# Zeroing mostly off GpSimd, one product with C of four on GpSimd, and padded k by sequence

**Trace summary.** How to read it: one execution, slowest core, us unless ns; L and a number is a source line. 1 busy time by engine, 2 the same in 40 slices (tenths; PEclk the granted TensorE clock), 3 DMA queues, 4 the chain that set the end, 5 groups by cost and what they waited for, 6 DMA issues and landing times.

```text
span 561.5 us, 7343 instructions; the slowest of 8 cores (554.1 to 561.5 us)
## 1 busy us (share of the span) xinstructions
PE 429.5 (77%) x2456; PEld 278.4 (50%) x2456; DVE 403.0 (72%) x909; ACT 282.1 (50%) x572; POOL 146.2 (26%) x81
## 2 busy tenths in 40 slices
PE   0577798788689888999996546758676858988893
PEld 0133465556346556698873112223222346877783
DVE  6889843525775451255675799999998887898994
ACT  0033255555154546636446574534444134989793
POOL 7600300103130010010103347647566010112215
PEclk9999899999789999999997558877969797999997
DMA  5044700002022000000003396289484000000001
GB/s 124 4 105 129 223 2 1 2 11 48 0 63 69 2 1 2 1 1 2 0 1 67 95 202 117 77 110 230 105 115 92 0 1 1 1 1 1 2 0 37
DMA packets 17284, 28.70 MB, mean 51 GB/s; under 512 B 1544, under 2 KB 5920, under 8 KB 17120
## 3 DMA queue, kind: packets, MB, share of 16 engines
q1 hardware_dynamic: 17248, 28.25, 23.5%
HBM read 24.31 MB, written 0.66 MB: 44 GB/s over the span
## 4 chain that ended last, share of the span: by engine, by line
PE 44%; DVE 23%; issue 16%; ACT 10%; DMA 3%; POOL 3%; POOLq 0%; DVEq 0%; SPq 0%; ACTq 0%
DVE sb_mx L1013 5%; PE ps_wide L673 3%; PE ps_am L691 3%; DVE ps_wide L1190 3%; PE ps_bb L776 3%; PE ps_am L776 3%; ACT sb_tmp L1472 3%; DVE sb_stack L1200 2%; PE ps_wide L840 2%; PE ps_wide L603 2%; DMA sb_stack<-bc_scratch 2%; PE ps_wide L675 2%; PE ps_wide L842 2%; PE ps_bb L867 2%; PE ps_wide L841 2%
## 5 line engine op out<-in xcount | busy, mean ns | idle before, releaser
L819 PE MATMUL ps_wide<-sb_stack,sb_first 128*128 128x512 f32 x128 | 79.9, 767 | 36.8 <-DVE sb_stack L1200 36.7
L1723 POOL TENSOR_TENSOR sb_stack<-sb_stack 128x1024 f32<-128x1024 f32 x32 | 74.5, 2349 | 58.7 <-DVE sb_stack L1208 23.1
L819 PEld LDWEIGHTS ps_wide<-sb_stack,sb_first 128*128 128x128 f32 x128 | 28.6, 241 | 85.4 <-DVE sb_stack L1200 61.6
L1472 ACT ACTIVATE sb_tmp<-ps_wide 128x384 f32<-128x384 f32 x92 | 42.9, 491 | 32.3 <-PE ps_wide L677 18.0
L673 PE MATMUL ps_wide<-sb_masks 128*128 128x256 bf16 x128 | 37.3, 291 | 12.1 <-ACT sb_tmp L1472 8.4
L1566 ACT ACTIVATE ps_am<-sb_tmp,sb_rest 128x255 f32<-128x255 f32 x64 | 27.6, 466 | 36.6 <-DVE ps_wide L1190 36.5
L1013 DVE TENSOR_REDUCE sb_mx<-ps_wide 128x2 f32<-128x512 f32 (+1 forms) x48 | 30.9, 684 | 18.3 <-PE ps_wide L650 18.1
L1712 POOL TENSOR_TENSOR sb_rstd<-sb_ve,sb_minus_half 128x4 f32<-128x4 f32 (+1 forms) x10 | 13.0, 1296 | 116.5 <-DVE sb_ve L1306 92.5
L1190 DVE TENSOR_TENSOR_SCAN ps_wide<-ps_am,sb_stack 128x512 f32<-128x512 f32 x32 | 38.4, 1217 | 6.5 <-POOL sb_stack L1723 6.0
L1683 POOL TENSOR_TENSOR sb_turned<-sb_turned,sb_stack 128x512 f32<-128x512 f32 x16 | 20.5, 1288 | 78.7 <-ACT sb_stack L1610 78.7
L1566 ACT ACTIVATE ps_bb<-sb_tmp,sb_rest 128x255 f32<-128x255 f32 x64 | 27.5, 463 | 25.8 <-DVE ps_wide L1190 25.7
(11 more groups left out here) (234 smaller groups left out, 1169.0 us busy)
## 6 DMA issues: line engine op xcount, KB each, us to landing
sb_stack<-bc_scratch SPq DMA_DIRECT2D x32, 256.0 KB, 7.5
sb_res<-bc_scratch SPq DMA_DIRECT2D x16, 256.0 KB, 6.0
sb_tmp<-bc_scratch SPq DMA_DIRECT2D x16, 256.0 KB, 7.6
sb_k_masked<-sb_tmp SPq DMA_DIRECT2D x16, 192.0 KB
sb_gu_raw<-in_gate_up SPq DMA_DIRECT2D x2, 1024.0 KB, 11.6
sb_w_raw<-in_w SPq DMA_DIRECT2D x1, 1024.0 KB, 8.7
sb_attn<-in_attn SPq DMA_DIRECT2D x1, 704.5 KB, 7.5
sb_rest<-in_rest SPq DMA_DIRECT2D x1, 524.5 KB, 5.9
```

Source lines behind the costliest of these rows:

```text
L819: mm(my.wide.buf(("y", chunks[c][0])), ident[:, :], my.hsr.buf(use), start=False, stop=(use[1:] == (NCH - 1, 1)), skip_group_check=True).t ...
L1472: A(my.pr.buf(use), my.wide.buf(use)[:, 0:PROB], ACT.Exp, scale=SCALE).then_inc(my.wide.sem_free(use), 1)
L1723: G(my.dbr.buf(use).rearrange("p (j d t) -> p j d t", j=2, d=ND), my.brow[:, c % ROW_BUFS, :, :].unsqueeze(2).to_broadcast([P, 2, ND, S]), ...
```

**Starting point.**

| | us |
|---|---|
| median of 3 runs | 564.79 (563.45 to 565.41) |
| profiled execution | 563.5, span 561.5 |
| TensorE busy | 429.5 (77%) |
| VectorE busy | 403.0 (72%) |
| ScalarE busy | 282.1 (50%) |
| GpSimd busy | 146.2 (26%) |

**Reference program.**

```python
score = jnp.einsum('bhqd,bhkd->bhqk', q, k) / math.sqrt(HEAD_DIM)     # 16 heads of 8
...
dA = jnp.exp(dt[..., None] * A)                                       # 256 channels x 16 states
dBu = dt[..., None] * Bm[:, :, None, :] * u[..., None]
def step(h, e):
    da, dbu, c = e
    h = da * h + dbu
    y = jnp.einsum('bdn,bn->bd', h, c)
    return (h, y)
```

**Patch.** Each pair's four zeroed parts are now spread: for pair 0 two on GpSimd, one on VectorE, one on ScalarE; for pair 1 three on ScalarE and one on VectorE, all early. In odd chunks the second state is scanned into an SBUF buffer of its own and GpSimd multiplies it by C, with a semaphore of its own (`pool_times`). The rows of k come in 8 transfers, those of the first sequence first, each sequence with its own semaphore. The strings of the order are new ones on all engines.

```diff
+def by_pool(use):
+
+    return use[1] % 2 == 1 and use[2] == 1
...
-    slots = [("zero", 0), ("norm",), ("zero", 1), ("x_turn",), ("zero", 2), ("zero", 3)]
+    slots = [("norm",), ("x_turn",), ("ones",)]
...
     "tensor": (
-        "1000001010100111010100011000001001010101000101001011100100110101010011010010101010101011010100010100"
...
-        "10101010101010101101010000111"
+        "0001011001000010100000101010101010010101001011001000100100101000101010100110111011011011011010101101"
...
+        "11111110000000000101110"
...
+    def times_done(self, use):
+
+        mine = by_pool(use)
+        done = sum(by_pool(u) == mine for u in STATES[:STATES.index(use) + 1])
+        return (self.pool_times.sem if mine else self.hsr.full), done
...
+        self.pool_states = [stack[:, (2 + b) * T:(3 + b) * T] for b in range(2)]
+        self.pool_times = signal("pool_times")
...
-                for j in range(4):
-                    rows = slice(j * BLOCK, (j + 1) * BLOCK)
-                    sp.dma_start(my.ks_f[rows, :].rearrange("p (g j t) -> p g j t", g=HG, t=T)[:, :, j, :],
-                                 my.k_groups[rows, :, :]).then_inc(my.masked.sem, 16)
+                for s in range(NSEQ):
+                    for j in range(4):
+                        rows, cols = slice(j * BLOCK, (j + 1) * BLOCK), slice(s * S, (s + 1) * S)
+                        sp.dma_start(my.ks_f[rows, :].rearrange("p (g j t) -> p g j t", g=HG, t=T)[:, :, j, cols],
+                                     my.k_groups[rows, :, cols]).then_inc(my.masked[s].sem, 16)
...
-                    sp.wait_ge(*my.hsr.filled((*chunks[c - ROW_BUFS], 1)))
+                    for j in range(2):
+                        sp.wait_ge(*my.times_done((*chunks[c - ROW_BUFS], j)))
...
-                    pe.wait_ge(*my.masked.at(16 * 4 * (a + 1)))
                     pe.wait_ge(*my.ones_in.at(16 * H))
+                if g == 0:
+                    pe.wait_ge(*my.masked[s].at(16 * 4 * (a + 1)))
...
-                if (c, j) != (0, 0):
-                    dve.wait_ge(my.hsr.full, 2 * c + j)
-                V.tensor_tensor_scan(my.state, my.dar.buf(use), my.dbr.buf(chunks[c])[:, j * T:(j + 1) * T], 0.0,
+                if by_pool(use):
+                    if c >= 4:
+                        dve.wait_ge(*my.times_done((*chunks[c - 4], 1)))
+                elif (c, j) != (0, 0):
+                    before = STATES.index(use) - 1
+                    dve.wait_ge(*my.times_done(STATES[before - by_pool(STATES[before])]))
+                to = my.pool_states[c // 2 % 2] if by_pool(use) else my.state
+                V.tensor_tensor_scan(to, my.dar.buf(use), my.dbr.buf(chunks[c])[:, j * T:(j + 1) * T], 0.0,
                                      ALU.mult, ALU.add).then_inc(my.dar.sem_free(use), 1)
...
+            def zero(my, n):
+
+                cols = slice(n * 16 * T // ZEROS, (n + 1) * 16 * T // ZEROS)
+                V.memset(my.ks_f[:, cols], 0.0).then_inc(my.zeroed.sem, 1)
...
             def times_slot(my, c, j):
-                times_c(my, c, j)
+                if not by_pool((*chunks[c], j)):
+                    times_c(my, c, j)
...
+            def zero(my, n):
+
+                A(my.ks[:, n * H // ZEROS:(n + 1) * H // ZEROS, :],
+                  nothing[:, :].unsqueeze(1).to_broadcast([P, H // ZEROS, T]), ACT.Copy).then_inc(my.zeroed.sem, 1)
...
+            act.wait_ge(nothing_set, 1)
+            zero(pairs[0], 3)
+            for n in range(3):
+                zero(pairs[1], n)
...
+            def times_c(my, c, j):
+
+                use = (*chunks[c], j)
+                if by_pool(use):
+                    pool.wait_ge(*my.dar.released(use))
+                    pool.wait_ge(*my.c_in[c % ROW_BUFS].at(16 * (c // ROW_BUFS + 1)))
+                    pool.wait_ge(*my.hsr.emptied(use))
+                    G(my.hsr.buf(use).rearrange("p (d t) -> p d t", d=ND),
+                      my.pool_states[c // 2 % 2].rearrange("p (d t) -> p d t", d=ND),
+                      my.crow[c % ROW_BUFS][:, j, :].unsqueeze(1).to_broadcast([P, ND, S]), ALU.mult)\
+                        .then_inc(my.pool_times.sem, 1)
...
+            zero(pairs[0], 0)
+            zero(pairs[0], 1)
```

More of the change, by code:

```diff
@@ L192 @@
     "sync": (
[L193 to L196, removed]
+        "0000001001001010111001111000011010100001001000000100110011110101100100011001110001011101111011111000"
@@ L197 @@
+        "1011101100000100110000111001111010111010111001110010111000010011011011001000000001011101110000101010"
+        "0010100111100010011111100010110001101100010001111100000011111111001101001101110100110110101010001011"
+        "11111111010000000110001"
     ),
     "tensor": (
-        "1000001010100111010100011000001001010101000101001011100100110101010011010010101010101011010100010100"
-        "1011100101111001010101010100111100101101010011001110110001110100110010001111110000000010011000010100"
@@ L201 @@
-        "1100100011111010010010110010111101110110011011011101011010101010110010111000001011111001011100010011"
-        "10101010101010101101010000111"
+        "0001011001000010100000101010101010010101001011001000100100101000101010100110111011011011011010101101"
+        "1011010001010101010110101010110100111001010110111000101111000111111001001111001010001111001001011100"
+        "0000011011100111100011000110110001111111010011011101101110010110010101000100000011010001000001011111"
+        "11111110000000000101110"
@@ L203 @@
     ),
     "vector": (
[L205 to L208, removed]
+        "0001110001000001001000001111001010010101001001000111000011100000101001011101110101111011010010111000"
@@ L209 @@
+        "1100110101001110011010100101011001110110101000101010110000110101101111010100010101101101001001010111"
+        "1010110100101010101010001010111110101010111100101010101111010100101110010100001010101001100000011111"
+        "11111110000000000110101"
     ),
     "scalar": (
-        "1100010000011110000011100101000000010110000110100111100101010101000111101001001110100011001001000110"
-        "1110101010011101010101010011011100101011100101101101000110101010101001100110010101101010000110010001"
@@ L213 @@
-        "0101000001111101001110010100101001011110011101010110011011101010111001001001110101101101010101001100"
-        "11101010011010101101010010101"
+        "0001001001000011000100100011101001101010001011000101000101010010010101000111010101110111001101101110"
+        "1101101000001001110110011100110101010101101101100000100110011010100111110101000011100111001010111101"
+        "0011011001000111010001111100010110110011001100101110101110100111011010010101011000001010000001011111"
+        "11111110000000000101011"
@@ L215 @@
     ),
     "gpsimd": (
[L217 to L220, removed]
+        "0000000000001011000001001000000001011100110101000011110110110111011101111101011001111011010101010111"
@@ L221 @@
+        "0001110101111000010010100001110110011100101001001101001101100010110100010110111011001011001010001010"
+        "1101101011010101100001011010101110011001011101001011101111100100001001110010100100101110000010011111"
+        "11011111010000000010101"
     ),
@@ L384, in __init__ @@
         self.high_out, self.low_out = signal("high_out"), signal("low_out")
-        self.zeroed, self.ones_in, self.masked = signal("zeroed"), signal("ones_in"), signal("masked")
+        self.zeroed, self.ones_in = signal("zeroed"), signal("ones_in")
+        self.masked = [signal(f"masked{s}") for s in range(NSEQ)]
         self.doubled, self.high_top = signal("doubled"), signal("high_top")
@@ L448, in build_program @@
         minus_half = sb("minus_half", [P, 2, NT])
+        nothing = sb("nothing", [P, 1])
         tanh_bias = sb("tanh_bias", [P, E1])
@@ L475, in build_program @@
         half_set, low_set, spreads_ready = sem("half_set"), sem("low_set"), sem("spreads_ready")
-        ones_set = sem("ones_set")
+        ones_set, nothing_set = sem("ones_set"), sem("nothing_set")
         spread_steps = Signal(sem("spread_steps"))
@@ L487, in load, with head_rows @@
                     sp.dma_start(dst, src).then_inc(loaded, 16)
[L489 to L494, removed]
+            def head_rows(my):
+                sp.wait_ge(*my.zeroed.at(ZEROS))
+                sp.wait_ge(ones_set, 1)
+                for h in range(H):
                     rows = slice(TOP + h // 4 * 8 + h % 4, TOP + h // 4 * 8 + 8, 4)
@@ L569, in late_loads @@
                     load(LOAD_LATE, late_loaded)
-            work = {"zero": head_rows, "spread": spread, "max": late_loads, "route0": load_down, "dbc": dbc, "times": chunk, "store": store}
+            work = {"ones": head_rows, "spread": spread, "max": late_loads, "route0": load_down, "dbc": dbc, "times": chunk, "store": store}
             for n, slot, *which in slots["sync"]:
@@ L817, in sum_y @@
                 use = (*chunks[c], j)
-                pe.wait_ge(*my.hsr.filled(use))
```

(15 more changed lines are left out.)

**Estimate beforehand.** VectorE was taken to bound the kernel, stretched by GpSimd at the start and the limit in the state stage. Start 5, transfers of k 1 and state stage 8 us sum to 14: 564.8 - 14 = 551 us, range 540 to 563.

**After the run.** Change in run time: -3.4%.

The changed kernel takes 547.58 us (median, 544.82 to 549.86), against 565.1 us before on the same chip: a ratio of 0.9659, 95% interval 0.9611 to 0.9707. The kernels of the experiments ran on two chips, each beside the kernel before, so differences between kernels are taken from these ratios: 0.01 of the ratio is 5.65 us, and such a difference is known to 4 to 5 us either way.

What follows compares the result with a forecast made beforehand.

Steps and rivals of the forecast that it cites:

- the start: Opening of the kernel, where GpSimd's zeroing stretches VectorE's work: 3.5 to 7 us of the savings stay, taken as 5 us.
- the recurrence: State stage, limited by VectorE: sixteen products, 10.8 us, move to GpSimd, and 8 us of gain stay.
- the normalising: Pair 0's four steps on VectorE at the kernel's start: 5.86 us falls to an estimated 1 us, about 5 us gained.
- the first rope products: First two rope products at the kernel's start, 3.57 us beside later zeroing: 2 us gained.
- the transfers of k: Bringing k by sequence before the first score: at most 1 us gained, since 4 issues still precede that score.
- the first copy of x: On ScalarE at the start: four zeroings, estimated 2 us each, hold it to about 11 us instead of 14.5 us.
- waits: State stage: GpSimd at 87 per cent of VectorE's time per chunk, C's rows fetched later; 3 us taken back.
- the strongest way to a slower kernel: New order or GpSimd's product delaying scans: 15 to 20 us new idle time, 568 us; chance of slower 0.13.

**Why the prediction was right, and which terms were off.**

- **Forecast: 14 us gained, 551 us, from two terms, the start and the recurrence. Measured: 547.6 us instead of 565.1 us, 19 us by the ratio 0.9659.** The direction and both mechanisms held; the size of the start was taken too small. The main cause of the measured outcome is work taken off VectorE's path in two places: with the sixteen products with C put back on VectorE alone the kernel took 558.5 us (ratio 0.990), and with the zeroing put back on GpSimd alone 553.8 us (0.981). But it shows only together with an order of the queues that suits it (below).

- **Forecast: without GpSimd's zeroing beside them, the normalising gets 5 us and the first rope products 2 us shorter, and 5 us of this stay. Right for the normalising, too small for the rest.** The normalising fell from 5.86 to 1.12 us, as said. But the 2 us were read from the rope products' own 3.57 us, and those only stood in the queue behind six small casts, which took 6.36 us before and 0.61 us after. So VectorE had 4.7 + 5.8 us to give at the start, and the first score came at 31.9 us instead of 41.2 us; with the old order of the queues and all the work moved it came at 32.9 us. The term that was mis-sized is this one: 5 us were forecast for the start, and 1 us for the transfers of k, and 9.3 us came at the first score and 9.6 us at the first scan. With the zeroing alone put back, in the new order, the first score came 7.7 us later and the kernel lost 8.7 us by the ratio; there the second pair's normalising, 5.87 us long, stood in the way of the first pair's rope products, in the place where the casts stood before.

- **Forecast: ScalarE's four zeroings hold the first copy of x to about 11 us. The time was right, by luck.** The copy came at 10.72 us, but ScalarE had ended its zeroings at 9.33 us and waited 1.38 us for TensorE, whose turning of x began at 9.60 us, when the transfer of the masks had landed. The normalised x was there at 8.30 us. So a transfer held the copy and not the zeroing, on all eight cores.

- **Forecast: the transfers of k by sequence give at most 1 us.** Put back to four, they gave 549.1 us; the first score came 1.6 us later. A little more than said there, and too little to be told from nothing in the whole time.

- **Forecast: the recurrence loses 10.8 us of VectorE's time and gives 3 us back in waits, 8 us stay. Nearly right, in part by luck.** The stretch from first to last scan fell from 124.3 to 114.9 us, 9.4 us, and the waits rose by 1.7 us (6.2 to 7.9 us, means over the cores). But two effects lie in this. Inside the new order the moved products are worth more: 127.7 us with them on VectorE, 114.9 us with them on GpSimd. And the new order costs the recurrence some 3 us by itself: 127.2 us with all the work as before, against 124.3 us in the old order. The forecast had no price for the order. GpSimd, busy for 74.6 + 20.2 us of it, was not the new limit.

- **Forecast: the strongest way to a slower kernel is the new order, which leaves one pair alone, or GpSimd's product in the way of the next product with B. Both were there, but in the changed kernel neither outweighed the gain.** The new order, with all the work as before, does cost time: 570.7 us (ratio 1.012). And GpSimd's products did make the scans wait, in the old order: with the old order and the moved work VectorE idled 12.3 us in the recurrence instead of 6.2 us, and the kernel took 563.9 us (ratio 1.000), so the whole gain was gone. What the forecast missed is that the work was priced by its engine and not by its place in that engine's queue. In the old order GpSimd's short power for pair 0 stood ahead of pair 1's last product with C and waited for pair 0's statistics: the product, ready at 434.05 us, began at 438.98 us, and from the last scan to the next layer's first gate 20.7 us passed instead of 14.0 us before. With that one power placed behind the product, and nothing else changed, this stretch took 13.4 us and the kernel 553.4 us (ratio 0.979). So of the 19 us by which the old order is behind the new one with the moved work, about 12 us went with this one place, 7.3 us of them seen in the stretch. The rest, about 8 us, lies in the recurrence above all (121.2 and 123.1 us in the two kernels with the old order, against 114.9 us), and there in waits for the most part (12.3 and 14.2 us of idle time, against 7.9 us). No run shows which places of the old order make these waits.

- Why VectorE stands still beside a zeroing: one normalising step of 128x128 took up to 5.29 us in the kernel before, and 0.34 us elsewhere. In the Trainium skill, "SBUF — State Buffer", section "Who interferes with whom", VectorE in a mode that uses two ports and GpSimd hold a shared pair of ports in turn, and the later one is blocked fully. The trace agrees that it is a full block: 5.29 us is the whole run of three zeroings, which began 0.08 us ahead of the step. No row shows the mode of the step, so that the ports are the reason is not shown here; that GpSimd's zeroing is what stretches the step is, by the run that put it back.

- Why the products with C do not do the same: the scans took 1.216 us with GpSimd busy for 94.8 us of the recurrence, and 1.217 us with 74.5 us before, and none of the 64 scans of any core took more than 1.232 us in either kernel. The same section of the Trainium skill's page "SBUF — State Buffer" states that a VectorE instruction with at most one input in SBUF, outside those modes, does not contend with GpSimd. The scans read one operand from PSUM and one from SBUF, and the trace agrees.

**What to carry to other kernels.**

When a piece of work moves to an idle engine, look not only at its busy share but at the instructions that stand before it in its queue, above all near the end of a stage: one 1 us operation that waited for the other half of the problem cost 7 us there. Order and placement have to be changed and judged together: here the new order alone lost 7 us by its ratio, the moved work in the old order gained nothing, and both together gained 19 us. When an instruction looks stretched, look at what stands ahead of it on its own engine before you price it: here the block lay on the casts and not on the rope products. Zero a tile at the start on an engine that does not block another: GpSimd's free time was paid for with VectorE's, while ScalarE's cost nothing that the traces show.

**What the runs showed of the hardware.**

Two of the groups of the normalising before, core 1 (duration ns: least, median, most):

```profile
L1317 DVE TENSOR_SCALAR sb_rows<-sb_rows,sb_mv,sb_rstd x8: 328/343/5290, 7.3 to 29.0; 128x128 f32<-128x128 f32 x8
L1317 DVE TENSOR_SCALAR sb_rows<-sb_res,sb_mv,sb_rstd x8: 339/342/346, 107.8 to 147.1; 128x128 f32<-128x128 f32 x8
```

One step waited 5.29 us, which is not one zeroing (1.80 us) but three in a row: the block did not end at the first of them. It is not always the whole run either: with the zeroing put back on GpSimd, the first step took 3.54 us on two of the eight cores, two zeroings, and the third step then 1.90 us, beside the last one (first pair of sequences). Nor is every VectorE instruction held: its own zeroing at 2.75 us of the changed kernel, beside one of GpSimd's, took 1.76 us, as did the other one at 12.19 us, with no zeroing beside it. ScalarE zeroes a part of 128x2048 in 1.83 us (7.30 us for four) and VectorE in 1.76 us, about as fast as GpSimd, and ScalarE's blocked nobody: VectorE's memsets and statistics beside it took 1.76 and 0.87 us, as they did elsewhere.
